# A third tile of each attention batch summed by TensorE from the table in SBUF, and a new order of the bursts around the head

**Profiler page.** The page is one execution under the profiler, slowest core; times in us unless marked ns, Lnnn a source line. Parts: engine busy times, 40 slices in busy tenths (PEclk is TensorE's granted clock), DMA queues, the critical chain, the costliest instruction groups (busy, mean ns, idle before and its releaser), DMA issues.

```text
span 11844.5 us, 171732 instructions
## 1 busy us (share of the span) xinstructions
PE 7751.8 (65%) x51030; PEld 6310.3 (53%) x51030; DVE 5638.3 (48%) x18634; ACT 4126.7 (35%) x10816; POOL 7659.6 (65%) x7948
## 2 busy tenths in 40 slices
PE   0298741165555555999677777757777776777776
PEld 0188631144444444788566556545656554656655
DVE  8555500055555545223455555555555555555555
ACT  0199500034444442010233333333333333333332
POOL 2877777747777771000477777757777766777775
PEclk8555675576667666999888888878788887888888
DMA  9144441145555540788555555545555554555554
GB/s 296 43 102 103 105 126 44 44 109 149 148 146 147 149 102 16 244 250 249 151 159 158 159 157 158 159 113 159 159 157 159 157 147 124 158 160 159 157 160 131
DMA packets 1489318, 1709.03 MB, mean 144 GB/s; under 512 B 684282, under 2 KB 1199398, under 8 KB 1488288
## 3 DMA queue, kind: packets, MB, share of 16 engines
q1 hardware_dynamic: 1150800, 1294.43, 36.0%
q0 software_dynamic: 253984, 321.17, 12.6%
q10 hardware_dynamic: 83664, 82.78, 2.1%
HBM read 1433.00 MB, written 266.21 MB: 143 GB/s over the span
## 4 chain that ended last, share of the span: by engine, by line
POOL 52%; issue 19%; PE 18%; DVE 7%; DMA 2%; DVEq 1%; ACT 0%; POOLq 0%; SPq 0%; PEldq 0%; ACTq 0%
POOL sb_HG L704 38%; POOL edge_counts L758 13%; PE sums L1104 5%; PE sums L1228 4%; PE psC L1377 2%; DVE sb_ACC L2308 2%; DMA sb_HG<-attention_table,sb_NOW 1%; PE psA L1228 1%; PE psB L1228 1%; PE psD L1228 1%; PE psC L1228 1%; DVE sb_HG L1537 1%; DVE sb_HG L1538 1%; DMA edge_counts<-sb_HG 0%; PE psD L1356 0%
## 5 line engine op out<-in xcount | busy, mean ns | idle before, releaser
L704 POOL DMA_INDIRECT sb_HG<-attention_table,sb_NOW x4674 | 4454.2, 953 | 2817.2 <-issue 1405.1
L1377 PE MATMUL psC<-sb_BOUNDS 128*128 128x300 bf16 x14994 | 2155.5, 302 | 68.3 <-DMA sb_BOUNDS<-picks 66.2
L758 POOL DMA_INDIRECT edge_counts<-sb_HG x1625 | 1632.9, 1005 | 698.4 <-issue 490.1
L830 ACT ACTIVATE sb_H<-sb_iota_row,sb_H 128x128 f32<-128x128 f32 x6656 | 2029.6, 388 | 103.6 <-PE sums L1104 33.4
L704 POOL DMA_INDIRECT sb_HG<-feature_table,sb_NOW x1612 | 1544.0, 958 | 596.1 <-issue 491.0
L1377 PEld LDWEIGHTS psC<-sb_BOUNDS 128*128 128x128 bf16 x14994 | 1463.5, 101 | 628.6 <-DMA sb_BOUNDS<-picks 114.1
L2308 DVE TENSOR_TENSOR sb_ACC<-sb_ACC,sums 128x100 f32 x4992 | 1274.8, 255 | 1045.3 <-PE sums L1104 496.9
L1104 PE MATMUL sums<-sb_HG 128*128 128x100 f32 x9984 | 1678.7, 344 | 63.0 <-PE psC L1377 46.4
L1104 PEld LDWEIGHTS sums<-sb_HG 128*128 128x128 f32 x9984 | 1642.7, 259 | 108.1 <-issue 106.9
L1114 PEld LDWEIGHTS sums<-sb_HG 128*128 128x128 f32 x6656 | 1305.3, 296 | 354.0 <-issue 353.6
L1114 PE MATMUL sums<-sb_HG 128*128 x6656 | 1330.4, 382 | 173.5 <-issue 85.4
(11 more groups left out here) (539 smaller groups left out, 9858.7 us busy)
## 6 DMA issues: line engine op xcount, KB each, us to landing
sb_BOUNDS<-picks SPq DMA_DIRECT2D x2142, 224.0 KB
sb_HG<-edge_counts SPq DMA_DIRECT2D x1152, 256.0 KB, 3.4
picks<-sb_BOUNDS SPq DMA_DIRECT2D x357, 448.0 KB, 3.0
sb_H<-rel_rows SPq DMA_DIRECT2D x312, 512.0 KB
sb_HG<-in_edge_attr_dram SPq DMA_DIRECT2D x201, 384.0 KB
edge_counts<-sb_LW ACTq DMA_DIRECT2D x12, 6272.0 KB, 42.3
sb_HG<-attention_table,sb_NOW POOLq DMA_INDIRECT x4674
edge_counts<-sb_HG POOLq DMA_INDIRECT x1625
```

Source lines behind the costliest of these rows:

```text
L704: pool.indirect_dma_start(to, None, rows, bass.IndirectOffsetOnAxis(ap=index, axis=0)).then_inc(landed, 16)
L758: pool.indirect_dma_start(every_count, bass.IndirectOffsetOnAxis(ap=slot_of[:, f:f + 1], axis=0), tally[:, f:f + 1], None).then_inc(scatte ...
L830: last = nc.scalar.activation(apart[place][:, c, :], iota_row[:, :], ACT.Abs, bias=REL_neg[place][:, ds(k + c, 1)])
L1377: last = nc.tensor.matmul(psC[:, 0:PARTS * WT], pick_ring[:, piece % PICK_RING, k, :], table_parts[:, s, :, :].rearrange("p t d -> p (t d) ...
```

**Timings so far.**

| what | us |
|---|---|
| median of three runs (lowest, highest) | 11819.04 (11816.0, 11850.14) |
| the profiled execution, its own time / its span | 11846.31 / 11844.5 |
| GpSimd busy / TensorE matmul busy / VectorE busy, whole span | 7659.6 / 7751.8 / 5638.3 |
| attention, 7800 to 9500 us: GpSimd / TensorE / VectorE busy of 1700 | 1287.35 / 1215.17 / 890.83 |
| the mean granted TensorE clock in that stretch | 0.81 of full speed |
| one batch, 9004.88 to 9042.4 us: TensorE / VectorE busy of 37.52 | 27.35 / 19.94 |
| wait of VectorE's first instruction of a head for the last fetched rows | 2.16 |
| between the end of reply 2 and the instruction that asks for reply 3 having ended | 2.1 |
| one group of logits on TensorE (L1343, 8 matmuls) | 0.41 |
| last one-hot matmul of a row to `place_row` on VectorE, and its length | 0.53 and 0.47 |
| issue of the last piece of picks to its first matmul (9034.1 to 9038.52) | 4.4 |

**Reference program.**

```python
for l in range(3):
    h = (x @ W[l]).reshape(N, 4, 24)
    alpha_s, alpha_d = einsum(h, a_src), einsum(h, a_dst)
    e = leaky_relu(alpha_s[src] + alpha_d[dst], 0.2)
    m = segment_max(e, dst)
    ex = exp(e - m[dst])
    alpha = ex / (segment_sum(ex, dst)[dst] + 1e-16)
    x = relu(segment_sum(h[src] * alpha, dst) + bias[l])
```

**Patch.** One more tile of each batch after a layer's first is made by TensorE (three of 32, so GpSimd fetches 29 in place of 30). TensorE's order per batch becomes: reply 4 of the batch, four pieces of row 1, edges 0 and 1, three pieces of row 1, edges 2, all of row 2, reply 0 of the next head, edges 3, replies 1 to 3, and then all of row 0 of the batch after. Before it was: reply 4, four pieces of row 0, edges 0 and 1, all of row 1, reply 0, edges 2, replies 1 and 2, edges 3, reply 3, three pieces of row 0. VectorE places row 0 inside the tail, does sixteen additions between placing rows 1 and 2, ahead of the head, and so has eight left for the head, whose first three places for them are passed over. SyncE loads the first five pieces of row 0 ahead of the batch's other loads. The picks, made in an earlier layer, have three tiles each, in a ring of six in place of eight.

```diff
--- before.py
+++ after.py
@@ -72,11 +72,11 @@
     CHUNKS = SORTED // P
     LANDINGS = EP
     EARLY = 10
-    PICKED = 2
+    PICKED = 3
     PICK_AT = (BG - 1) * U
     PIECE = 7
     PIECES_OF_ROW = NB // PIECE
-    GEN_RING, PICK_RING = 8, 5
+    GEN_RING, PICK_RING = 6, 5
     PIECE_STEP = 2
     FILLING = 12
     CHASE_RING = 5
@@ -613,8 +613,8 @@
                         sp.wait_ge(SEM["lane_ask"], t.base["lane_ask"] + LANE_ASKS * (b - 2) + HEAD_ASKS)
                     sp.dma_start(bounds_now[b % 2], bounds_kept[:, BOUND * b:BOUND * (b + 1)]).then_inc(bounds_in[b % 2], 16)
 
-                def load_picks(b, i):
-                    for c in range(PIECES_OF_ROW):
+                def load_picks(b, i, pieces=range(PIECES_OF_ROW)):
+                    for c in pieces:
                         n = pick_piece(l, b, i, c)
                         if n >= PICK_RING:
                             sp.wait_ge(pick_used, n - PICK_RING + 1)
@@ -628,6 +628,8 @@
                 load_bounds(0)
                 load_bounds(1)
                 for b in range(BATCHES):
+                    if b:
+                        load_picks(b, 0, range(PICK_RING))
                     for j in range(2):
                         sp.wait_ge(SEM["st_ready"], 4 * b + (t.base["st_ready"] + 2 * j - 2))
                         sp.dma_start(row_now[:, 2 * j:2 * j + 2, :].rearrange("p b a -> p (b a)"),
@@ -636,7 +638,8 @@
                     if b >= 2:
                         load_bounds(b)
                     if b:
-                        for i in range(PICKED):
+                        load_picks(b, 0, range(PICK_RING, PIECES_OF_ROW))
+                        for i in range(1, PICKED):
                             load_picks(b, i)
 
             sp.wait_ge(due_ready, 1)
@@ -1386,7 +1389,7 @@
                     logits(0, q)
                 for n in range(HEAD_ASKS):
                     reply(0, 0, n)
-                sum_row(1, 0, range(0, 3))
+                sum_row(1, 0, range(PIECES_OF_ROW))
 
                 def batch(it, half, more=True):
 
@@ -1410,21 +1413,22 @@
 
                     pe.wait_ge(SEM["hot_built"], 8 * it + (t2.base["hot_built"] + BG * half + 1))
                     reply(it, half, HEAD_ASKS)
-                    sum_row(b + 1, 0, range(3, PIECES_OF_ROW))
+                    sum_row(b + 1, 1, range(0, 4))
                     add_edges(0)
                     add_edges(1)
                     logits_next(0)
-                    sum_row(b + 1, 1, range(PIECES_OF_ROW))
+                    sum_row(b + 1, 1, range(4, PIECES_OF_ROW))
+                    add_edges(2)
+                    sum_row(b + 1, 2, range(PIECES_OF_ROW))
                     reply_next(0)
-                    add_edges(2)
+                    add_edges(3)
                     logits_next(1)
                     reply_next(1)
                     reply_next(2)
-                    add_edges(3)
                     logits_next(2)
                     reply_next(3)
                     logits_next(3)
-                    sum_row(b + 2, 0, range(0, 3))
+                    sum_row(b + 2, 0, range(PIECES_OF_ROW))
 
                 for it in range(BATCHES // 2):
                     batch(it, 0)
@@ -2231,7 +2235,13 @@
                                                   ALU.add, ALU.max))
                     assert (lanes.steps, lanes.asks) == (HEAD_STEPS, HEAD_ASKS)
 
-                def tail(it, half):
+                def place_row(b, i):
+                    dve.wait_ge(row_summed, picked_row(l, b, i) + 1)
+                    v.tensor_reduce(G[:, BG * (b % 2) + BG - 1, i, :],
+                                    psC[:, 0:PARTS * WT].rearrange("p (t d) -> p d t", t=PARTS), AX.X, ALU.add)\
+                     .then_inc(row_placed, 1)
+
+                def tail(it, half, more):
 
                     lanes = Lanes(it, half, HEAD_STEPS, HEAD_ASKS)
                     step, steps_done, ask_lane, reply = lanes.step, lanes.steps_done, lanes.ask, lanes.reply
@@ -2260,6 +2270,8 @@
                      .then_inc(SEM["exponent"], 1)
                     dve.wait_ge(SEM["exp_made"], 4 * it + (t.base["exp_made"] + 2 * half + 2))
                     ask_lane(v.tensor_scalar(worth, worth, -1.0, None, ALU.add))
+                    if more:
+                        place_row(batch_no + 1, 0)
                     reply()
                     step(v.tensor_scalar(scales[:, :], psD[:, 3 * P:3 * P + HEADS], 1.0, None, ALU.add))
 
@@ -2279,17 +2291,19 @@
                     v.tensor_tensor(rows, rows, w.unsqueeze(3).broadcast_to([P, 2 * U, HEADS, C]), ALU.mult)\
                      .then_inc(SEM["rows_ready"], 1)
 
-                def place_row(b, i):
-                    dve.wait_ge(row_summed, picked_row(l, b, i) + 1)
-                    v.tensor_reduce(G[:, BG * (b % 2) + BG - 1, i, :],
-                                    psC[:, 0:PARTS * WT].rearrange("p (t d) -> p d t", t=PARTS), AX.X, ALU.add)\
-                     .then_inc(row_placed, 1)
-
                 class Adds:
 
 
                     def __init__(self, it, half):
                         self.it, self.half, self.tile, self.blocks = it, half, 0, None
+                        self.left_out = 3
+
+                    def in_head(self, n):
+
+                        if self.left_out:
+                            self.left_out -= n
+                        else:
+                            self(min(n, BT - self.tile))
 
                     def __call__(self, n):
                         for k in range(self.tile, self.tile + n):
@@ -2310,7 +2324,7 @@
                         self.tile += n
 
                 def batch(it, half, more=True, last=False):
-                    tail(it, half)
+                    tail(it, half, more)
                     if not last:
 
                         sources(it + 1, half)
@@ -2318,8 +2332,6 @@
 
                     weigh(BG * half)
                     weigh(BG * half + 2)
-                    if more:
-                        place_row(2 * it + half + 1, 0)
                     adds(1)
                     if more:
                         turned(it, BG * (half + 1))
@@ -2327,7 +2339,9 @@
                     adds(7)
                     if more:
                         place_row(2 * it + half + 1, 1)
-                        head(it + half, 1 - half, adds, lambda q: turned(it, BG * (half + 1) + q))
+                        adds(2 * U)
+                        place_row(2 * it + half + 1, 2)
+                        head(it + half, 1 - half, adds.in_head, lambda q: turned(it, BG * (half + 1) + q))
                     adds(BT - adds.tile)
 
                 for q in range(BG):
```

**Effect.** Run time went up by 1.8%.

The changed kernel takes 12032.42 us (median; 12027.51 to 12046.65) where the kernel before took 11824.22 us beside it. The ratio is 1.0177, with a 95% interval of 1.0165 to 1.0189: slower by 208 us, or 1.36 us for each of the 153 batches that have such rows (208.2 / 153). The profiled execution took 12036.97 us, its span 12035.2 us.

The account below looks back on a forecast made before the run. TensorE's round was to bound: 30.5 us of work plus open waits made 36.8, pick waits 38.0, with the clock 38.4 us a batch, 0.9 more than before, 140 us in all: 11,960 us, range 11,640 to 12,230.

Parts of the forecast that it names:

- Fetches bound the kernel before, and one fewer is worth 190 us if nothing else is longer: GpSimd in attention layers: 30 fetches make 37.5 us a batch, 29 make 36.2, 190 us over 153 batches.
- The round through TensorE replaces the fetches as the bound: TensorE's work and waits per batch were to exceed GpSimd's 36.2 us, so fetches would no longer bound.
- The third row's 6.5 us of matmuls are what lengthens the round: On TensorE: the new row's 49 matmuls at 132 ns add 6.5 us to 27.35 us busy a batch.
- Edge groups 2 and 3 come out of the slow stretch and give back 3.4 us: Group 2 leaves the slow stretch behind reply 0, 3.58 us against 1.9; group 3 may too: up to 3.4 us back.
- The waits: TensorE waits that the fixed order leaves open, for replies and picks, come on top of 30.5 us of work.
- For reply 2: TensorE's wait for reply 2 in the head: 3.07 us.
- For reply 3: TensorE's wait for reply 3 in the head: 2.1 us less 0.4 us of logits.
- From row 2 to reply 0: From row 2's last matmul over its placing to reply 0: a wait of about 1.5 us.
- For picks: A ring of five pieces taking 4.4 us to come costs perhaps 0.6 us for each of two bursts.
- The clock costs one or two microseconds: Replies with little work may lower the clock before row 0; a few microseconds at half speed add one or two.
- A group of logits takes 0.4 us: Logits in the head were priced at 0.4 us, taken off the 2.1 us wait for reply 3.
- the way to a faster kernel: Clock stays full throughout, picks come in time, GpSimd's 36.2 us stays the bound: about 11,635 us; chance of faster 0.38.

**Why the prediction was right in its direction, and where its steps were wrong.**

The prediction was 11,960 us, slower by 140; measured were 208 us more. It gave slower a chance of 0.52, so the direction was called with little confidence.

The main cause: the new order lets TensorE stand idle for 3.6 us between replies 1 and 2, with nothing to fill that wait, lets its clock fall there, and then puts a whole row of 49 matmuls between reply 3 and reply 4, so that reply 4 starts 5.3 us after VectorE asked for it. The round through TensorE and VectorE grows to 39.0 us in the mean, above the 36.2 us of 29 fetches and the 37.5 us of 30 before. With three of row 0's seven pieces moved into the idle stretch, the same work took 11658.42 us, 374 us less than the changed kernel and 1.5% less than the kernel before.

Means over 147 rounds of each profiled execution, in us, from one reply 4 to the next; "head" is VectorE's first instruction of a head, and "row 0" the part of that row (its matmuls in brackets) that stands between reply 3 and reply 4:

| kernel | round | reply 4 to head | head to reply 2 | reply 2 to reply 4 | row 0 |
|---|---|---|---|---|---|
| before | 37.64 | 19.39 | 7.86 | 10.39 | 3.46 (21) |
| changed | 38.98 | 20.11 | 6.32 | 12.55 | 8.54 (49) |
| three pieces of row 0 moved into the wait | 36.44 | 20.60 | 6.83 | 9.00 | 5.31 (28) |
| 21 spare matmuls in the wait | 38.52 | 20.10 | 6.35 | 12.07 | 8.25 (49) |
| row 0 split as before, wait empty | 39.44 | 24.51 | 6.36 | 8.58 | 4.91 (21) |
| new order, two rows | 38.96 | 18.35 | 8.00 | 12.60 | 8.50 (49) |
| row 2 with 7 of its 49 matmuls | 39.50 | 18.94 | 8.00 | 12.56 | 8.45 (49) |
| old order, three rows | 40.92 | 23.82 | 6.79 | 10.31 | 3.46 (21) |

- **Fetches bound the kernel before, and one fewer is worth 190 us if nothing else is longer.** Right. Before, all 153 heads with placed rows waited for a fetch (519.1 us in all). Once the order was repaired the kernel was 178 us faster than before (11836.83 to 11658.42), or 1.17 us a batch against 1.25 us for a fetch, and 89 heads waited for a fetch again.
- **The round through TensorE replaces the fetches as the bound.** Right. Only six heads wait for a fetch in the changed kernel, and GpSimd waits 372.0 us for TensorE to free its rows, where it was 19.2.
- **The third row's 6.5 us of matmuls are what lengthens the round.** Wrong, the step that failed. The sum added TensorE's busy time and its waits, as if less work would mean a shorter round. With the new order and only two rows the kernel took 12034.84 us, as long as with three (12032.42). Those 6.5 us lie beside VectorE's sixteen additions, which the new order puts ahead of the head. Without the row the head starts 1.8 us sooner, but TensorE waits 5.7 us for it, its clock drops, edge group 3 takes 3.58 us in place of 1.93, and reply 2 comes no sooner. Leaving out 42 of the third row's 49 matmuls even made the kernel slower, 12120.87 us. In the old order the third row did lengthen the round, by 3.3 us and not by 6.5, as about half of it went into a wait for fetches that had been there: 12342.03 us against 11836.83.
- **Edge groups 2 and 3 come out of the slow stretch and give back 3.4 us.** Right: 2.00 and 1.93 us in place of 3.58 and 3.57. The old order with a third row is 310 us slower than the changed kernel.
- **The waits.** Too much was put in: 7.5 us in all, where TensorE is idle for 5.6 us of a mean round. For reply 2, 3.07 us were carried over and 3.33 measured in the mean (3.62 in the round from 9001 to 9040 us), because reply 1 now ends sooner and VectorE's chain behind it does not. For reply 3, 1.7 us were put in and 0.1 measured: in the kernel before, two of VectorE's additions stood between the end of reply 2 and its asking for reply 3, which took 2.1 us. Now none does, it takes 1.2 us, and the group of logits behind reply 2 fills 1.07 of them. From row 2 to reply 0, 1.5 us were put in and 1.06 measured. The 0.53 us from a row's last matmul to its placing was read where VectorE was still weighing; where VectorE is free it is 0.14 (9039.59 to 9039.73 in the kernel before). For picks, 1.2 us were put in and hardly any were measured (0.3 us within row 2 of that same round). Why the picks now come in time was not tested.
- **The clock costs one or two microseconds.** About right in size, but the sum took only 0.4 of it: 38.0 us and one or two would be 39 to 40, not 38.4. Between 9028 and 9031.8 us of the changed kernel's profile the granted clock was 0.51, and row 0 took 8.54 us in the mean (7.96 behind that stretch) where 49 matmuls at 132 ns are 6.5.
- **A group of logits takes 0.4 us.** Wrong for two of the four. Behind replies 2 and 3 they take 1.07 us each, at a granted clock of 0.51 here and just as long at 1.00 with the wait filled; behind an edge group 0.35 to 0.41 us were enough at either clock. The second stands on the chain between reply 3 and row 0 and costs 0.7 us. No run shows the reason.

So TensorE's busy time was 33.3 us in place of 30.5, its open waits 5.6 in place of 7.5. That 38.4 us came near 39.0 is in part luck: the errors had opposite signs.

How much of the 374 us is the clock's? The smaller part. Keeping TensorE busy with 21 spare matmuls in the wait gave 64 us, for the clock then fell one stretch later and row 0 still took 8.25 us. With the three pieces in the wait, the stretch from reply 2 to reply 4 shrank by 3.6 us in the mean, of which the 21 matmuls that left are 2.8 at 132 ns each. The other 0.8 us is by its size the clock's: 0.3 for the replies and 0.5 within row 0, whose rest was granted 0.72 in the mean. Some 1.0 us was lost again ahead of reply 2, where heads now wait for fetches.

The Trainium skill (TensorE: Matmul & The Clock Gate, "HAM oscillation — how this bites in real kernels") tells of bursts that each start at half clock because of a wait ahead of them. The trace agrees, with 0.51 and 0.61 granted in the two stretches behind the 3.6 us wait. But the wait was not all of it here: with the wait filled, 0.63 was still granted in the first 4.0 us of row 0.

Splitting row 0 as before, with the wait left empty, took 12106.51 us: 4.0 us left the stretch between reply 2 and reply 4, and 4.4 came back between reply 4 and the head. So it is not the row's place alone that costs, but that no piece of it lies where TensorE is idle anyway. The Trainium skill (PSUM — Partial Sum Buffer, "Engine vs sequencer instructions") says that matmuls start and complete in program order. The trace agrees: TensorE stood still for 3.62 us with row 0 behind two replies in its list, and did that row afterwards.

Not settled: what row 0 at full clock throughout would be worth, since no run kept the clock up there in every round. An estimate from the rows above: row 0 is 2.1 us longer than at full clock and the replies 0.3, so the round would be about 36.6 us, close to the 36.2 of the fetches. The prediction named as the way to a faster kernel that the clock stays up throughout and the picks come in time. The picks did, and from reply 0 to reply 2 the granted clock was 0.96 in the mean, but in row 0 it was 0.75. The profiled run of before (11846.31 us) was 27 us above its median of the first three runs; its attention began at 5759.7 us, against 5734 to 5741 us in the traces of all other kernels, the one with two rows and eight ring slots among them. So the changed making of picks is no likely reason for that difference, but it was not tried by itself.

**What to carry to other kernels.**

Where two engines hand a chain to and fro, price a change by walking one round in both engines' fixed orders, not by adding up busy times: 42 matmuls fewer made this kernel slower, and the same matmuls in another place made it 3% faster. Put bulk work into the waits that the chain leaves, in pieces no longer than the wait, and leave as little as possible between a request and its reply. A wait that has become visible behind a slower engine can also cost clock in the burst that follows. Judge such a burst by its mean over many rounds: row 0 took between 7.70 and 9.35 us in the same execution.

**What the runs showed of the hardware that I had not expected.**

- Less work on TensorE, slower work on TensorE: in the same order with row 2 gone, edge group 3 went from 1.93 to 3.58 us, through the clock: the stretch from reply 0 to reply 2 was granted 0.59 in the mean in place of 0.96. The mean granted clock of the whole run was 0.80 with three rows and 0.745 with two, in the same time.
- 21 matmuls that fill a wait did not keep the clock up behind the two short stretches of replies and logits that follow: TensorE was busy for 2.78 of 3.5 us there, and was granted 0.63 in the 4.0 us that followed. With 21 matmuls of real work in the same place the clock was at 1.00 through the rest of row 0 in 30 of 147 rounds, and fell in the others.
- A group of eight logits matmuls that takes 0.35 to 0.41 us behind an edge group took 1.07 us behind a reply, at full and at half clock alike. The profile puts 0.26 us of idle time just before such a group down to the engine's own issue; the rest is not explained.
